# Sparse-and-local attention: a rebuilt head loop with narrower compressed scores, a VectorE mask and a late query norm

## Reference, cut to what the change touches

The network is two layers of two attentions and a feed-forward part each. The change touches only the first attention, for 1024 tokens and 16 heads. Every query attends in two ways: to the best 8 of the 256 compressed entries (one for four tokens) that end at or before it, and to a band of local keys that reaches 128 tokens back. Queries and local keys are normalised by their root mean square and turned by a rotary embedding; the two results are averaged and projected.

## Time and profile before

| | |
|---|---|
| Time, median of 3 runs | 1510.19 us (1509.92 to 1510.34) |
| Profiled execution, its own time | 1506.97 us |
| Its span | 1505.3 us |
| TensorE matmul busy | 1341.0 us (89% of the span) |
| VectorE busy | 979.1 us (65%) |
| ScalarE busy | 886.5 us (59%) |
| GpSimd busy | 489.4 us (33%) |
| Local score products (line 590), first to last start | 66.4 to 507.8 us |
| Groups in the stretch 150 to 400 us: projections' bias adds (line 629) | 72 steps in 250 us |

### The profile page before, as it was taken

One profiled execution on the slowest core, in us unless ns is written; L12 is line 12 of the kernel. 1 busy time (PEld: TensorE's weight loads), 2 busy tenths in 40 slices (PEclk: granted clock), 3 DMA queues, 4 the chain that ended last, 5 costly groups with the idle time before them and its releaser, 6 DMA issues. The chain is left out here.

```text
span 1505.3 us, 27504 instructions
## 1 busy us (share of the span) xinstructions
PE 1341.0 (89%) x9166; PEld 1004.7 (67%) x9166; DVE 979.1 (65%) x3086; ACT 886.5 (59%) x2574; POOL 489.4 (33%) x819
## 2 busy tenths in 40 slices
PE   3599999999999898987899998898697998899789
PEld 1499999999999785884544443685364765455466
DVE  4699999999999454453679992424267346687231
ACT  2289889889889503503467778333574414557631
POOL 2244544544544132451500000452021331123443
PEclk9699999999999999987869999998798998799999
DMA  4010000000000202000000000003000100000000
GB/s 164 19 33 17 16 31 16 16 31 16 16 32 2 85 0 74 1 1 7 1 2 2 2 2 2 1 1 101 1 2 1 43 7 1 2 3 3 2 1 28
DMA packets 20356, 29.52 MB, mean 20 GB/s; under 512 B 3985, under 2 KB 17057, under 8 KB 19873
## 3 DMA queue, kind: packets, MB, share of 16 engines
q1 hardware_dynamic: 20256, 28.23, 5.7%
HBM read 26.91 MB, written 1.05 MB: 19 GB/s over the span
## 5 line engine op out<-in xcount | busy, mean ns | idle before, releaser
L2124 ACT ACTIVATE arena<-ps 128x512 f32<-128x512 f32 (+3 forms) x384 | 184.4, 582 | 56.4 <-PE ps L1858 56.1
L1977 DVE TENSOR_REDUCE btlow<-ps 128x1 f32<-128x512 f32 x256 | 159.4, 684 | 46.4 <-PE ps L1849 46.3
L726 POOL TENSOR_TENSOR xn<-xn,h_cross 128x128 f32<-128x128 f32 x128 | 65.9, 515 | 186.4 <-DVE h_cross L640 186.4
L807 ACT ACTIVATE h_probs<-h_probs,h_recip 128x256 f32<-128x256 f32 (+1 forms) x256 | 107.8, 468 | 15.4 <-DVE h_recip L657 13.0
L733 POOL TENSOR_TENSOR h_rs<-h_ms,a_power 128x2 f32<-128x2 f32 x128 | 91.0, 711 | 10.0
L638 DVE SCALAR_TENSOR_TENSOR xn<-h_qkv,h_rs,arena 128x128 f32<-128x128 f32 x256 | 92.5, 361 | 1.9 <-POOL h_rs L733 1.9
L1849 PE MATMUL ps<-btst 48*128 48x512 f32 x256 | 82.8, 469 | 2.9 <-ACT btst L2087 0.8
L544 PE MATMUL ps<-a_wh,xl 128*128 128x384 f32 x256 | 83.7, 408 | 0.9 <-PEq L286 0.9
L563 PE MATMUL ps<-ident,h_probs 128*128 128x128 f32 x432 | 72.4, 282 | 12.2 <-ACT h_probs L807 11.5
L798 ACT ACTIVATE xn<-h_qkv 128x128 f32<-128x128 f32 x256 | 78.8, 325 | 4.6 <-DVE h_qkv L629 4.6
L781 ACT ACTIVATE h_probs<-ps,h_negmax 128x256 f32<-128x256 f32 (+1 forms) x128 | 58.9, 460 | 34.5 <-DVE xn L672 33.8
(11 more groups left out here) (412 smaller groups left out, 3644.7 us busy)
## 6 DMA issues: line engine op xcount, KB each, us to landing
a_w<-in_wqkv SPq DMA_DIRECT2D x16, 384.0 KB, 3.1
a_bias<-in_bqkv SPq DMA_DIRECT2D x16, 192.0 KB, 3.2
a_wo<-in_wo SPq DMA_DIRECT2D x1, 2048.0 KB, 12.1
arena<-in_w_gu SPq DMA_DIRECT2D x4, 512.0 KB, 8.8
i_gu<-in_wq_gu SPq DMA_DIRECT2D x1, 1408.0 KB, 6.0
arena<-in_b_win SPq DMA_DIRECT2D x1, 1280.0 KB, 6.0
x<-in_x SPq DMA_DIRECT2D x1, 1024.0 KB, 5.2
kept<-in_mask_a SPq DMA_DIRECT2D x1, 1024.0 KB, 8.4
```

What stands on the lines that cost most here:

```text
L807: ins = nc.scalar.activation(probs[:, m % 2, c0:c1], probs[:, m % 2, c0:c1], ACT.Copy, scale=recip[:, m % 2, j:j + 1])
L1977: nc.vector.tensor_reduce(tops[:, h, t, c:c + 1], scores, AX.X, ALU.max).then_inc(piece_read, 1)
L2124: nc.scalar.activation(probs[b % PROBS][:, e, c0:BANK], ps[:, bank_of("st", i), c0:BANK], ACT.Exp, scale=float(DH) ** -0.5).then_inc(exp_r ...
```

```diff
+        near, ends = sb("near", [P, 2 * P]), sb("ends", [P, P // RATIO], BF16)
...
-            sp.dma_start(a["mask"], d["mask_a"]).then_inc(mask_in, 16)
+            sp.dma_start(a["near"][:], d["near_a"]).then_inc(mask_in, 16)
+            sp.dma_start(a["ends"][:], d["ends_a"]).then_inc(mask_in, 16)
...
         def end_col(t):
-            return SPARSE + P * (((t + 1) * P // RATIO + P - 1) // P)
+            return SPARSE + (t + 1) * P // RATIO
         def blocks(t):
-            return range(first_col(t) // P, end_col(t) // P)
+            return range(first_col(t) // P, (end_col(t) + P - 1) // P)
+        def keys(t, b):
+            return min(P, end_col(t) - b * P)
...
                         for j in range(2):
                             mm = nc.tensor.transpose(ps[:, FLIP, j * P:(j + 1) * P], turn[:, m % 2, j, :], ident[:])
                         mm.then_inc(flipped, 1)
+                    m = n - 3
+                    if live(m, first, last):
+                        t = m % T
+                        lo, hi = first_col(t), end_col(t)
+                        bank = SCORE + m % 2
+                        pe.wait_ge(flip_ready, i - 2)
+                        if m >= 2 or not first:
+                            pe.wait_ge(exp_ready, i - 4)
+                        q = qkT[:, m % KV_RING, 0, :]
+                        for b in range(lo // P, 2):
+                            nc.tensor.matmul(ps[:, bank, b * P:(b + 1) * P], q, qkT[:, (m - 1 + b) % KV_RING, 1, :],
+                                             start=True, stop=True)
+                        nc.tensor.matmul(ps[:, bank, SPARSE:hi], q, ckT[:, 0:hi - SPARSE], start=True, stop=False)
+                        nc.tensor.matmul(ps[:, bank, hi - P // RATIO:hi], identb[:], ends[:], start=False,
+                                         stop=True).then_inc(scores_done, 1)
...
-                            mm = nc.tensor.matmul(ps[:, CTX, 0:P], value, probsT[:, m % 2, b * P:(b + 1) * P],
+                            rows = keys(t, b)
+                            value = (qkv[:, (m - 1 + b) % V_RING, 2 * DA:3 * DA] if b < 2 else ckv[0:rows, b - 2, DA:2 * DA])
+                            mm = nc.tensor.matmul(ps[:, CTX, 0:P], value, probsT[0:rows, m % 2, b * P:(b + 1) * P],
                                                   start=(b == blocks(t)[0]), stop=(b == blocks(t)[-1]))
                         mm.then_inc(ctx_done, 1)
-                    m = n - 3
-                    if live(m, first, last):
-                        t = m % T
-                        lo, hi = first_col(t), end_col(t)
-                        bank = SCORE + m % 2
-                        pe.wait_ge(flip_ready, i - 2)
-                        if m >= 2 or not first:
-                            pe.wait_ge(exp_ready, i - 4)
-                        nc.tensor.matmul(ps[:, bank, lo:hi], identb[:], mask[:, t, lo:hi], start=True, stop=False)
-                        q = qkT[:, m % KV_RING, 0, :]
-                        for b in range(lo // P, 2):
-                            nc.tensor.matmul(ps[:, bank, b * P:(b + 1) * P], q, qkT[:, (m - 1 + b) % KV_RING, 1, :],
-                                             start=False, stop=False)
-                        nc.tensor.matmul(ps[:, bank, SPARSE:hi], q, ckT[:, 0:hi - SPARSE], start=False,
-                                         stop=True).then_inc(scores_done, 1)
...
+            nc.vector.memset(probs[:], 0.0).then_inc(cleared, 1)
+            dve.wait_ge(cleared, 1)
             dve.wait_ge(tables_ready, 1)
+            dve.wait_ge(mask_in, 32)
...
-                    m = n - 1
+                    m = n
                     if live(m, first, last):
-                        dve.wait_ge(rstd_ready, i)
-                        for j in range(2):
-                            r = rs[:, m % 2, j:j + 1]
-                            row = qkv[:, m % V_RING, j * DA:(j + 1) * DA]
-                            nc.vector.scalar_tensor_tensor(turn[:, m % 2, j, :], row, r, straight[:, j, m % T, :],
-                                                           ALU.mult, ALU.mult)
-                            ins = nc.vector.scalar_tensor_tensor(
-                                cross[:, m % 2, j, :].rearrange("p (b c) -> p b c", b=2),
-                                row[:, 0:ROT_A].rearrange("p (b c) -> p b c", b=2)[:, ::-1, :], r,
-                                crossed[:, j, m % T, :].rearrange("p (b c) -> p b c", b=2), ALU.mult, ALU.mult)
-                        ins.then_inc(rope_ready, 1)
+                        if m >= 2 or not first:
+                            dve.wait_ge(flipped, i - 1)
+                        dve.wait_ge(qkv_ready, i + 1)
+                        row = qkv[:, m % V_RING, 0:2 * DA].rearrange("p (j c) -> p j c", j=2)
+                        nc.vector.tensor_tensor(turn[:, m % 2], row, straight[:, :, m % T, :], ALU.mult)
+                        nc.vector.tensor_tensor(
+                            cross[:, m % 2].rearrange("p j (b c) -> p j b c", b=2),
+                            row[:, :, 0:ROT_A].rearrange("p j (b c) -> p j b c", b=2)[:, :, ::-1, :],
+                            crossed[:, :, m % T, :].rearrange("p j (b c) -> p j b c", b=2), ALU.mult).then_inc(rope_ready, 1)
                     m = n - 4
                     if live(m, first, last):
...
-                        nc.vector.tensor_scalar(sums[:, m % 2, :], sums[:, m % 2, :], 1e-9, 2.0, ALU.max, ALU.mult).then_inc(sums_ready, 1)
-                        dve.wait_ge(sums_ready, i - 3)
+                        if t == 0:
+                            nc.vector.tensor_scalar(sums[:, m % 2, :], sums[:, m % 2, :], 1e-9, 1.0, ALU.max, ALU.mult).then_inc(sums_ready, 1)
+                            dve.wait_ge(sums_ready, pair * 2 + m // T + 1)
+                        if live(n - 3, first, last):
+                            dve.wait_ge(scores_done, i - 2)
                         nc.vector.reciprocal(recip[:, m % 2, :], sums[:, m % 2, :]).then_inc(recip_ready, 1)
...
-                        dve.wait_ge(scores_done, i - 2)
-                        nc.vector.tensor_reduce(negmax[:, m % 2, 0:1], ps[:, bank, lo:SPARSE], AX.X, ALU.max, negate=True)
-                        nc.vector.max(tops[:, m % 2, :], ps[:, bank, SPARSE:hi]).then_inc(tops_ready, 1)
+                        if not live(n - 4, first, last):
+                            dve.wait_ge(scores_done, i - 2)
+                        nc.vector.tensor_tensor_reduce(masked[:, m % 2, lo:SPARSE], ps[:, bank, lo:SPARSE], near[:, lo:SPARSE], 1.0,
+                                                       MASKED, ALU.add, ALU.max, tops[:, m % 2, 0:1])
+                        nc.vector.max(tops[:, m % 2, 1:9], ps[:, bank, SPARSE:hi]).then_inc(tops_ready, 1)
                         dve.wait_ge(tops_ready, i - 2)
-                        nc.vector.tensor_scalar(negmax[:, m % 2, 1:2], tops[:, m % 2, 0:1], -1.0, -MASKED * 1e-10,
-                                                ALU.mult, ALU.min)
-                        nc.vector.match_replace(marked[:, m % 2, 0:hi - SPARSE], tops[:, m % 2, :], ps[:, bank, SPARSE:hi],
+                        dve.wait_ge(rstd_ready, i - 2)
+                        nc.vector.tensor_scalar(negmax[:, m % 2, :], tops[:, m % 2, 0:2], rs[:, t, 0:1], -1.0,
+                                                ALU.mult, ALU.mult).then_inc(negated, 1)
+                        if t == 0:
+                            dve.wait_ge(negated, i - 2)
+                            nc.vector.tensor_scalar(negmax[:, m % 2, 1:2], negmax[:, m % 2, 1:2], -MASKED * 1e-10, None, ALU.min)
+                        nc.vector.match_replace(marked[:, m % 2, 0:hi - SPARSE], tops[:, m % 2, 1:9], ps[:, bank, SPARSE:hi],
                                                 PICKED).then_inc(stats_ready, 1)
...
-                    m = n - 1
-                    if live(m, first, last):
-                        pool.wait_ge(rope_ready, i)
-                        nc.gpsimd.tensor_tensor(turn[:, m % 2, :, 0:ROT_A], turn[:, m % 2, :, 0:ROT_A], cross[:, m % 2],
-                                                ALU.add).then_inc(turn_ready, 1)
                     if live(n, first, last):
+                        pool.wait_ge(rope_ready, i + 1)
+                        nc.gpsimd.tensor_tensor(turn[:, n % 2, :, 0:ROT_A], turn[:, n % 2, :, 0:ROT_A], cross[:, n % 2],
+                                                ALU.add).then_inc(added, 1)
                         pool.wait_ge(squares_ready, i + 1)
-                        nc.gpsimd.tensor_tensor(ms[:, n % 2, :], ssq[:, n % 2, :], eps[:], ALU.add).then_inc(ms_ready, 1)
+                        nc.gpsimd.tensor_tensor(ms[:, n % 2, :], ssq[:, n % T, :], eps[:], ALU.add).then_inc(ms_ready, 1)
                         pool.wait_ge(ms_ready, i + 1)
-                        nc.gpsimd.tensor_tensor(rs[:, n % 2, :], ms[:, n % 2, :], half_power[:], ALU.pow).then_inc(rstd_ready, 1)
```

(67 more changed lines are left out.)

## The result

The changed kernel takes 1492.5 us (median; 1491.1 to 1494.4) against 1510.1 us before (median of four runs): ratio 0.988, 95% interval 0.986 to 0.990, so 17.6 us less. 33 us less were forecast; the time lies inside the range, near its upper end.

The account below looks back on a forecast made before the run. TensorE was taken to bound the head loop; savings of 0.13, 0.04 and 0.17 us gave 3.13 us a step at best, but ScalarE would hold it at 3.21: 0.26 x 128 = 33 us less, 1477 us, range 1462 to 1494.

Parts of the forecast that it names:

- TensorE sets the pace: Head loop, 128 steps of about 3.47 us: TensorE, busy 59.2 of 60 us, bounds it, VectorE and ScalarE following closely.
- The mask: Head loop, TensorE: a 32-column mask matmul of some 0.06 us replaces the wide one of about 0.19, saving 0.13 us a step.
- Narrower compressed scores: Head loop, TensorE: 0.08 us less in tiles 4 to 7, nothing counted for tiles 0 to 3; 0.04 us a step.
- The wait ahead of the probabilities' transposes: Head loop: TensorE's idle 0.17 us a step, mostly for ScalarE's scaling, mostly goes through earlier scores and less VectorE work.
- The context products, which the sum left out: Head loop, TensorE: the sum, 0.34 us a step at best, counts mask, compressed scores and wait, nothing for these products.
- ScalarE takes part of the gain: Head loop: nearly full ScalarE, 3.10 us of work a step, holds the step at about 3.21 us instead of 3.13.
- hardly shrinks: Head loop: ScalarE's work stays nearly the same, 53.6 of 60 us busy, or 3.10 us a step.
- GpSimd's longer chain or the later reciprocal: Head loop, rival: either makes a new cycle between engines, steps of 3.55 us, 1520 us; chance of slower 0.05.
- The rest of the kernel stays: Outside the head loop: no change in time was counted; the whole forecast gain of 33 us is the loop's.

## Why the prediction was right about the direction and short on the size

The loop went from 459.1 to 438.5 us, a step of it from 3.48 to 3.34 us, where 3.21 was forecast. The main cause of the gain: TensorE, which sets the pace of the head loop, lost the wide mask matmul (0.183 to 0.028 us a step) and its wait ahead of the probabilities' transposes (0.12 us a step). The main cause of its being half of the forecast: the context products with 32 or 64 rows, which cost TensorE 0.19 us a step and took 11.5 us of the loop back.

- **TensorE sets the pace: right.** It was busy 59.2 of 60 us before and 60.0 after, at full clock both times.
- **The mask, forecast 0.13 us a step: right, a little more.** 0.155 us, since the 32-column matmul that stays holds TensorE 0.03 us and not 0.06, a figure that no row of the kernel before gave.
- **Narrower compressed scores, forecast 0.04 us a step: right in kind.** From the starts: 0.08 us in tiles 4 to 7 as forecast, and 0.04 us in tiles 0 to 3, where nothing was counted (the first of the two instructions shrinks with its width, 0.03 us at 32 columns for 0.11 at 128; the second stays at 0.11). In the mean 0.06 us.
- **The wait ahead of the probabilities' transposes, forecast 0.17 us a step at best: right, 0.12 us.** Both causes had a share: with the scores put back behind the context products, and all else as changed, 0.067 us of wait a step was there again, and the loop took 459.2 us, as much as before, against 438.5 us. The other 0.08 us a step of that isn't a wait: the context products, with few rows or many, cost so much more ahead of the scores than ahead of the projection. The new order alone in the kernel before took 8.5 us off the loop (ratio of the times 0.991, interval 0.989 to 0.993); there TensorE waited instead for the rotary parts, which come from VectorE, 58.2 of 60 us busy, through GpSimd.
- **The context products, which the sum left out: the step that failed.** The diff cuts them to as many rows as a tile has entries. The prediction put nothing in its sum for that, without a reason. From start to start it is 0.20 to 0.21 us for each of the two instructions of such a product and for the instruction ahead of it, and 0.11 us amid products with 128 rows (0.03 us for the last one ahead of a projection), and the projection's first matmul takes 0.02 us more. In half of the steps, those of tiles 0, 1, 4 and 5, that makes 0.38 us, or 0.19 us in the mean, and 0.155 + 0.06 + 0.12 - 0.19 = 0.145 us is the 0.142 us by which the step shrank. With all 128 rows again the loop took 427.0 us instead of 438.5 and the kernel 1475.3 us (ratio to before 0.976, interval 0.972 to 0.980), 2 us from the 1477 forecast, which is chance in part, as the step was 3.245 us then and not 3.21; rounded up to 96 rows the loop took 427.2 us (one run). In these two kernels the added rows hold an earlier tile's probabilities, which changes the output and not the work. The same cut put alone into the kernel before made the loop 12.5 us longer (ratio 1.009, interval 1.006 to 1.013). The Trainium skill, "TensorEngine Tiling (Array Packing)", section "Tiling Modes", lists modes of 128, 64 and 32 rows and says that "Mode switching requires drain". The runs fit that: 32 and 64 rows cost the same, 96 cost as little as 128, and the time is lost at such a product and at the instructions right beside it. That a drain is what takes it no trace shows. The Trainium skill's page "TensorE: Matmul & The Clock Gate", section "Why this matters for your kernels", has a single product of 32 rows take as long as one of 128 ("K=32 single mm = same time as K=128"). Here, amid products of 128 rows, it did not (0.21 us between starts against 0.11), and the measurement decides.
- **ScalarE takes part of the gain: not in the changed kernel, but with full rows.** It was expected to hold the step at 3.21 us instead of TensorE's 3.13. In the changed kernel TensorE didn't wait for it: the context products' longer times filled that room. With full rows the waits for its scaling showed, 0.09 us a step, at 3.245 us and with ScalarE 58.1 of 60 us busy. Cutting one square and one accumulator read a step there brought that to 3.172 us. That ScalarE's work "hardly shrinks" was a little too kind: its busy time a step grew from about 3.11 to 3.16 us (53.6 of 60 us in steps of 3.48, 56.7 in steps of 3.34), as the local exponential went from 475 to 605 ns.
- **GpSimd's longer chain or the later reciprocal, the rival for a slower kernel, at 1520 us:** GpSimd went from 28.7 to 39.1 of 60 us busy, and from 150 to 400 us TensorE waited neither for it nor for the scaling behind the reciprocal.
- **"The rest of the kernel stays":** its instructions do. It took 989.1 us in the profile of before and 996.7 us in that of after, by the granted clock (a mean of 0.80 and 0.70 in the same 50 us of the last attention, where most of it was lost). The profile of the kernel before with the scores' new order alone, whose rest is the old program, had 996.4 us too, so the rest of the change isn't needed for it. Whether where the loop ends sways the clock of what follows, or chance alone, isn't settled: over the eight kernels the rest took 989.1 to 998.3 us.

## What to carry to other kernels

Cutting a contraction to its live rows saves nothing on TensorE once it falls to 64 or less among products of 128 rows; here each visit, a product of two instructions and the switches around it, cost 0.38 us of a full engine. So leave such products full over rows that hold zeros, as the kernel before did, or stop at 96; what the zeros would cost in the changed kernel wasn't measured. When an engine is full, list every instruction of it that the diff touches and price each one, those that look neutral as well. In a pipeline, put the product that starts the longest round through the other engines ahead of those that end one, and look at what it puts in the other places and which engine is waited for next: here the order alone was worth 9 us of the loop, and then TensorE waited for the rotary parts, with VectorE 58.2 of 60 us busy.

## What the runs showed of the hardware

- A product of 64 or 32 rows amid ones of 128: 0.20 to 0.21 us from start to start for each of its two instructions, and 0.205 us for the instruction ahead of it, where 128 or 96 rows give 0.11. 64 and 32 rows cost the same. A local score instruction right behind such a product took 0.213 us as well, the first matmul of a projection only 0.02 us more than else.
- The last instruction of a 128-row or 96-row fp32 product of 128 columns is 0.03 us from the start of a projection matmul behind it, and 0.11 us from that of a score, transpose or mask matmul.
- A bf16 matmul of 32 columns holds TensorE 0.03 us, for 0.22 us at 512 columns; an fp32 one of 32 columns 0.03 us for its first instruction and 0.11 for its second.
- An exponential of 256 columns: 475 ns from PSUM with a bias tile, 605 ns from SBUF with bias and scale tiles. The compressed one of 256 columns, still from PSUM, went from 466 to 554 ns with the scale tile alone (610 ns in the kernel with full rows).
- The same program after the loop took 989 to 998 us over eight kernels, with a mean granted clock of 0.91 in the three shortest and of 0.90 in the others; a difference of a few us in one profile's whole span says little, and the length of the changed part says more.
